# Attention with heads in two 64-row groups, its maxima's matmuls around the score pairs, their parts cut on GpSimd, and a value product in column pieces

### Which function is being tuned?

```python
x = x + attn_a(layernorm(x))
x = x + ffn(layernorm(x))
x = x + attn_b(layernorm(x))
x = x + ffn(layernorm(x))
...
# both attentions: 16 heads of 8 features, causal
scores = einsum('bhqd,bhkd->bhqk', q, k) / sqrt(8)
scores = where(tril, scores, -inf)
ctx = einsum('bhqk,bhkd->bhqd', softmax(scores, -1), v)
```

### What does the change do?

The nine products are split into six large and three small ones. Two heads share a tile: one lies on partitions 0 to 47, the other on 64 to 111. Maxima are made of the large products alone, with a causal mask added by two matmuls of 64 rows; scores take two matmuls each, one for the large products and one for the small ones with the maximum's rows. Of the up to two banks of maxima that go with a pair of scores, one stands before it and one behind it, in different row groups. Reductions write partial maxima that one further reduction joins; GpSimd cuts them, one matmul turns them in `st`, and ScalarE copies them out. The turned output goes through `st` and a copy too. The value product is split at column 256. The parts on the partitions cost more stores in the projection.

```diff
+ROWG = 2
+SLOTS = HG // ROWG
 GROUPS = B * (H // HG)
 QB = S // P
 CH = 512
 PARTS = 3
-ROWS = PARTS * PARTS * HD
-MROW = 96
 VW = 32
+LARGE = [(0, 2), (1, 1), (2, 0), (0, 1), (1, 0), (0, 0)]
+SMALL = [(1, 2), (2, 1), (2, 2)]
+LROWS = len(LARGE) * HD
+SROWS = len(SMALL) * HD
+MROW = SROWS
+AROWS = LROWS
...
+def pieces(u):
+    _, n = unit_cols(u)
+    return [(0, 256), (256, n)] if n > 256 else [(0, n)]
...
+    for half in range(2):
+        if half:
+            steps += [("past", half, i, s) for i in range(4) for s in range(SLOTS)]
+        steps.append(("across", half, None, None))
+        steps += [("below", half, None, s) for s in range(SLOTS)]
+        steps += [("diagonal", half, None, s) for s in range(SLOTS)]
...
+BANKS = ROWG * len(STEPS)
+LOW_BANKS = ROWG * sum(half == 0 for _, half, _, _ in STEPS)
...
+        w = (u - LAG) % NU
+        scores = 0.83 * unit_cols(u)[1]
+        product = 2.0 * unit_cols(w)[1]
+        first = 0.0 if w in (0, LAST[0] + 1) else product * (pieces(w)[0][1] / unit_cols(w)[1])
+        time += [time[-1] + scores + first, time[-1] + 2 * scores + product]
+    order, given = [], 0
+    for u in range(NU):
+        w = (u - LAG) % NU
+        made = [("product", w, i) for i in range(len(pieces(w)))]
+        items = []
+        for pair in range(SLOTS):
+            goal = min(BANKS, round(BANKS * time[2 * u + pair + 1] / (0.95 * time[-1])))
+            n = min(ROWG, goal - given)
+            items.append(("scores", pair, tuple(range(given, given + n))))
+            given += n
+            if pair == 0 and w not in (0, LAST[0] + 1):
+                items.append(made.pop(0))
+        items += made
+        if u == 0:
+            items.append(("turn", 1, 0))
+        if u == 5:
+            items.append(("turn", 0, 1))
...
+    for large, q, kk, n in ((True, "qL", "kL", LROWS), (False, "qS", "kS", SROWS)):
+        for r in range(ROWG):
+            rows = slice(64 * r, 64 * r + n)
+            cols = slice(half * CH, (half + 1) * CH)
+            for dst, dram in ((k[q][par][rows, half, :, :], k[q + "_dram"]), (k[kk][par][rows, :, cols], k[kk + "_dram"])):
+                sp.dma_start(dst, bass.AP(dram.tensor, (g * HG + r) * n * S + half * CH,
+                                          [[S, n], [ROWG * n * S, SLOTS], [1, CH]])).then_inc(loaded[half][par], 16)
...
-                sp.dma_start(q_dram[seq, :, :, cols], parts[2 * c % 4][:]).then_inc(stored[0][c % 2], 16)
-                sp.wait_ge(third_done, 2 * c + 2)
-                for x, part, n, place in K_STORES:
-                    sp.dma_start(k_dram[x, seq, :, place:place + n, cols],
-                                 parts[(2 * c + 1) % 4][:, part:part + n, :]).then_inc(stored[1][c % 2], 16)
+                for s, names in enumerate((("qL", "qS"), ("kL", "kS"))):
+                    sp.wait_ge(third_done, 2 * c + s + 1)
+                    for name, runs in zip(names, PLACES[s]):
+                        for row, slot, n in runs:
+                            sp.dma_start(k[name + "_dram"][seq, :, row:row + n, cols],
+                                         parts[(2 * c + s) % 4][:, slot:slot + n, :]).then_inc(stored[s][c % 2], 16)
...
-                for a in range(PARTS):
-                    dst = qT[par][MROW + a:MROW + a + 1, half, :, :]
-                    sp.dma_start(dst.rearrange("o h (i q) -> o (h i) q", q=P),
-                                 mneg[:, a, :]).then_inc(m_loaded, 16)
+                n = PARTS * SLOTS * 4
+                for r in range(ROWG):
+                    dst = qS[par][64 * r + MROW:64 * r + MROW + PARTS, half, :, :]
+                    sp.dma_start(dst.rearrange("a s (i q) -> a (s i) q", q=P),
+                                 mrow[half][n * r:n * (r + 1), :]).then_inc(m_loaded, 16)
...
+            def cut_max(n, half):
+                parts = cut[half]
+                pool.wait_ge(joined, n + 1)
+                nc.gpsimd.tensor_tensor(parts[:, :, 0, :], mx[half][:], zero[:], ALU.add).then_inc(chain, 1)
+                pool.wait_ge(chain, 3 * n + 1)
+                nc.gpsimd.tensor_tensor(rest[:], mx[half][:], parts[:, :, 0, :], ALU.subtract).then_inc(chain, 1)
+                pool.wait_ge(chain, 3 * n + 2)
+                nc.gpsimd.tensor_tensor(parts[:, :, 1, :], rest[:], zero[:], ALU.add).then_inc(chain, 1)
+                pool.wait_ge(chain, 3 * n + 3)
+                nc.gpsimd.tensor_tensor(parts[:, :, 2, :], rest[:], parts[:, :, 1, :], ALU.subtract).then_inc(cut_done, 1)
...
+            def copy_max(n, half, at, bank):
+                act.wait_ge(st_ready, at + 1)
+                if not (isinstance(n, int) and n < 2):
+                    act.wait_ge(m_loaded, NM * (n - 1))
+                nc.scalar.activation(mrow[half][:], st[bank][0:MPARTS, 0, 0:P], ACT.Copy).then_inc(st_free, 1)
...
+                nc.scalar.activation(turned_o[c][:].rearrange("p i h w -> p (i h w)"), st[bank][:, 0, :],
+                                     ACT.Copy).then_inc(st_free, 1)
...
+            def max_bank(par, n, at, bank):
+                what, half, i, s = STEPS[n // ROWG]
+                r = n % ROWG
+                if not (isinstance(at, int) and at < RING):
+                    pe.wait_ge(ring_free, at - RING + 1)
+                rows, all64 = slice(64 * r, 64 * r + LROWS), slice(64 * r, 64 * r + 64)
+                q, kk, out = qL[par], kL[par], ring[bank]
+                first = half * CH
+                if what == "past":
+                    last = nc.tensor.matmul(out[:], q[rows, half, s, i * P:(i + 1) * P], kk[rows, s, 0:CH],
+                                            start=True, stop=True)
+                elif what == "across":
+                    for t in range(SLOTS):
+                        last = nc.tensor.matmul(out[:, 256 * t:256 * (t + 1)], q[rows, half, t, 2 * P:3 * P],
+                                                kk[rows, t, first:first + 2 * P], start=True, stop=True)
+                elif what == "below":
+                    nc.tensor.matmul(out[:, 0:P], q[rows, half, s, P:2 * P], kk[rows, s, first:first + P],
+                                     start=True, stop=True)
+                    last = nc.tensor.matmul(out[:, P:CH], q[rows, half, s, 3 * P:4 * P],
+                                            kk[rows, s, first:first + 3 * P], start=True, stop=True)
+                else:
+                    tiles = out[:].rearrange("p (t k) -> p t k", t=4)
+                    mask = k["mask"][all64, :].unsqueeze(1)
+                    nc.tensor.matmul(tiles, k["pick"][all64, 0, :], mask.broadcast_to([64, 4, P]),
+                                     start=True, stop=False, skip_group_check=True)
+                    nc.tensor.matmul(tiles[:, :, 64:P], k["pick"][all64, 1, :], mask[:, :, 0:64].broadcast_to([64, 4, 64]),
+                                     start=False, stop=False, skip_group_check=True)
+                    for b, t in enumerate(POSITIONS):
+                        last = nc.tensor.matmul(tiles[:, b, :], q[rows, half, s, t * P:(t + 1) * P],
+                                                kk[rows, s, first + t * P:first + (t + 1) * P],
                                                 start=False, stop=True, skip_group_check=True)
                 last.then_inc(ring_ready, 1)
...
+                nc.tensor.matmul(st[bank][0:MPARTS, 0, 0:P], cut[half][:].rearrange("p r a x -> p (r a x)"),
+                                 k["ident_bf"][:], start=True, stop=True).then_inc(st_ready, 1)
...
+            def scores(par, u, s, at, bank, before, after, lead):
                 c, j = UNITS[u]
                 q0, n = unit_cols(u)
-                if not (first and u == 0):
-                    pe.wait_ge(exp_done, 2 * NU * g + 2 * u + pair - 1)
-                for h in range(2):
-                    hh = 2 * pair + h
-                    mm = nc.tensor.matmul(st[pair][:, h, 0:n], kT[par][0:MROW + PARTS, hh, j * P:(j + 1) * P],
-                                          qT[par][0:MROW + PARTS, c, hh, q0 - c * CH:q0 - c * CH + n], start=True, stop=True)
-                mm.then_inc(st_ready, 1)
-            def product(g, par, u, very_first):
-                c, j = UNITS[u]
-                q0, n = unit_cols(u)
+                keys, queries = slice(j * P, (j + 1) * P), slice(q0 - c * CH, q0 - c * CH + n)
+                before()
+                st_wait(at)
+                for r in (1 - lead, lead):
+                    rows = slice(64 * r, 64 * r + LROWS)
+                    nc.tensor.matmul(st[bank][:, r, 0:n], kL[par][rows, s, keys], qL[par][rows, c, s, queries],
+                                     start=True, stop=False, skip_group_check=True)
+                for r in (1 - lead, lead):
+                    rows = slice(64 * r, 64 * r + AROWS)
+                    last = nc.tensor.matmul(st[bank][:, r, 0:n], kS[par][rows, s, keys], qS[par][rows, c, s, queries],
```

(167 more changed lines are left out.)

316 lines of the change are left out of this document (144 added, 172 removed).

### What did one profiled run look like?

One profiled execution on the slowest core, in us unless ns is written; L12 is line 12 of the kernel. 1 busy time (PEld: TensorE's weight loads), 2 busy tenths in 40 slices (PEclk: granted clock), 3 DMA queues, 4 the chain that ended last, 5 costly groups with the idle time before them and its releaser, 6 DMA issues. The chain is left out here.

```text
span 1812.0 us, 37813 instructions
## 1 busy us (share of the span) xinstructions
PE 1525.7 (84%) x10732; PEld 849.7 (47%) x10733; DVE 1205.3 (67%) x3099; ACT 861.0 (48%) x1350; POOL 600.7 (33%) x793
## 2 busy tenths in 40 slices
PE   4599999999998659887377999999999976688871
PEld 2334444444443538777333344444444436487771
DVE  7688888888883862222296888888888838522223
ACT  2336666666666213332252566666666652233323
POOL 5302121111111127777442112121212123377774
PEclk9689999999999759999765899999999986599996
DMA  4831111111110101111365112111111101011115
GB/s 124 251 125 41 40 40 40 40 40 40 40 40 1 36 16 46 46 46 45 83 189 177 28 33 49 34 46 35 45 37 43 27 1 47 12 47 45 46 44 154
DMA packets 119052, 105.02 MB, mean 58 GB/s; under 512 B 18704, under 2 KB 114128, under 8 KB 118736
## 3 DMA queue, kind: packets, MB, share of 16 engines
q1 hardware_dynamic: 108944, 85.08, 17.2%
q0 software_dynamic: 9216, 18.89, 3.8%
q10 hardware_dynamic: 832, 0.33, 0.1%
HBM read 62.56 MB, written 40.89 MB: 57 GB/s over the span
## 5 line engine op out<-in xcount | busy, mean ns | idle before, releaser
L760 DVE TENSOR_REDUCE aa_mx<-aa_ring 128x1 f32<-128x512 f32 (+3 forms) x608 | 369.4, 654 | 65.7 <-PE aa_ring L660 40.5
L760 DVE TENSOR_REDUCE ab_mx<-ab_ring 128x1 f32<-128x512 f32 (+3 forms) x608 | 369.2, 653 | 63.2 <-PE ab_ring L660 39.0
L634 ACT ACTIVATE aa_prob<-aa_st 128x1024 f32<-128x1024 f32 (+3 forms) x384 | 290.6, 809 | 177.8 <-PE aa_st L688 177.3
L634 ACT ACTIVATE ab_prob<-ab_st 128x1024 f32<-128x1024 f32 (+3 forms) x384 | 290.5, 809 | 168.2 <-PE ab_st L688 167.7
L657 PE MATMUL aa_ring<-kT,qT 96*128 96x512 bf16 (+3 forms) x768 | 229.8, 340 | 13.3 <-PEq L321 8.7
L657 PE MATMUL ab_ring<-kT,qT 96*128 96x512 bf16 (+3 forms) x768 | 229.9, 340 | 12.4 <-PEq L321 7.7
L610 POOL TENSOR_SCALAR_AFFINE_SELECT aa_prob<-aa_prob 128x512 f32<-128x512 f32 x128 | 81.3, 635 | 409.7 <-ACT aa_prob L634 409.6
L610 POOL TENSOR_SCALAR_AFFINE_SELECT ab_prob<-ab_prob 128x512 f32<-128x512 f32 x128 | 81.3, 635 | 408.1 <-ACT ab_prob L634 408.0
L688 PE MATMUL aa_st<-qT,kT 99*128 99x512 bf16 (+3 forms) x768 | 179.5, 326 | 3.0 <-ACT aa_prob L634 1.9
L688 PE MATMUL ab_st<-qT,kT 99*128 99x512 bf16 (+3 forms) x768 | 179.7, 327 | 2.0 <-ACT ab_prob L634 1.9
L706 PE MATMUL aa_pv<-aa_prob,v 128*32 128x512 f32 (+3 forms) x1536 | 163.5, 498 | 1.2 <-POOL aa_prob L610 1.0
(11 more groups left out here) (295 smaller groups left out, 2404.5 us busy)
## 6 DMA issues: line engine op xcount, KB each, us to landing
qT<-q_parts SPq DMA_DIRECT2D x192, 96.0 KB
kT<-k_parts SPq DMA_DIRECT2D x192, 96.0 KB
k_parts<-pa_parts SPq DMA_DIRECT2D x16, 256.0 KB, 3.1
w<-in_w SPq DMA_DIRECT2D x2, 2048.0 KB, 11.8
xn_rows<-xn SPq DMA_DIRECT2D x8, 512.0 KB, 3.4
pb_y<-expert_rows SPq DMA_DIRECT2D x16, 256.0 KB, 3.5
k_parts<-pb_parts SPq DMA_DIRECT2D x16, 256.0 KB, 3.1
close_y<-expert_rows SPq DMA_DIRECT2D x16, 256.0 KB, 5.1
```

The lines of the kernel that those rows point to most:

```text
L634: nc.scalar.activation(prob[u % PBUF][:, 2 * pair:2 * pair + 2, 0:n], st[pair][:, :, 0:n], ACT.Exp, scale=SCALE).then_inc(exp_done, 1)
L760: nc.vector.tensor_reduce(dst, ring[bank][:, 0:per * keys].rearrange("p (h k) -> p h k", k=keys), AX.X, ALU.max).then_inc(ring_free, 1)
```

### How long did it take before?

| what | value |
|---|---|
| median of 3 runs | 1809.85 us (1809.34 to 1811.36) |
| span of the profiled execution | 1812.0 us |
| TensorE (PE) busy | 1525.7 us, 84% |
| VectorE (DVE) busy | 1205.3 us, 67% |
| ScalarE (ACT) busy | 861.0 us, 48% |
| GpSimd (POOL) busy | 600.7 us, 33% |
| DMA | 105.02 MB, mean 58 GB/s |

### Did it help?

New time over old: 1.034, so slower.

The changed kernel takes 1871.83 us (median of 4 runs, 1869.42 to 1879.98), the kernel before 1810.61 us (4 runs, 1809.34 to 1812.79). The ratio is 1.034 with a 95% interval of 1.032 to 1.036: slower, where 1750 us was forecast. The profiled execution spans 1867.7 us, against 1812.0 us before.

A forecast was written before the change was run, and what follows sets the result against it. TensorE was taken to bound the kernel, at 29.9 us a group of four heads. From 1809.85 us, 77 us came off over 32 groups and 20 us went on for stores: 1753, rounded to 1750 us, range 1675 to 1825.

The forecast's parts named there:

- TensorE sets the pace: In a steady group of four heads before the change, TensorE is busy 118.70 of 119.60 us over four groups, VectorE 102.68 us.
- The row groups run side by side: In scores, maxima and masks, matmuls in the two 64-row groups overlap, so 61,440 columns cost half of 26.4 us.
- Half of all 61,440 columns, 13.2 us, a gain of 4.4 us a group: Scores, maxima and masks on TensorE fall from about 17.6 us to 13.2 us a group, before costs given back.
- a floor of 24.5 us of work: VectorE's reductions, joins and normalising take an estimated 24.5 us, so a group can't fall much under 25 us.
- the 27.5 us behind the forecast: Time of a group of four heads after the change: 29.9 us before, less a gain of about 2.4 us.
- The pieces of the value product, 0.7 us a group for eight more pieces: Eight more pieces of value product on TensorE, each with a change costing 0.09 us, take back 0.7 us a group.
- The chain on GpSimd, which cuts the maxima into parts, ends in time: Cutting maxima on GpSimd moves work off VectorE and lengthens a chain that should end in time; no cost was put down.
- Stores, 20 us for six more stored parts in each projection: Stores in two projections grow from 12 to 18 parts, 6.3 MB more each, put down at 10 us each.
- The rival, no overlap at all and 2135 us,: Row groups don't overlap: TensorE gets 8.8 plus 0.7 us more in each of 32 groups, about 2135 us; slower given 0.18.

### Why was the prediction wrong?

The forecast was 1750 us: 77 us off in the attention loops (2.4 us in each of 32 groups of heads), 20 us on for stores. Measured were 1871.8 us, with 44 us more in the loops (1.3 us a group, 31.37 in place of 30.06 us) and 12.6 us more in the projections.

**TensorE sets the pace: right.** It is busy for 120.42 of 125.48 us in four groups after the change, at the full granted clock, and VectorE for 97.74 us.

**The row groups run side by side: right.** Six matmuls of 512 columns, three in each row group, take 0.75 us with the change to the value product in it, where 0.43 ns a column would make 1.3 us of them. This is also what the Trainium skill says in "TensorE: Matmul & The Clock Gate", Part 3 on row and column tiling: matmuls in different row groups run concurrently; the trace agrees, by that 0.75 us.

**Half of all 61,440 columns, 13.2 us, a gain of 4.4 us a group: this step failed.** The sum put the 40,960 columns of scores, maxima and masks before at 17.6 us, halved the 61,440 after, since two row groups share them, and gave 1.3 us back for pairs of scores with only one bank of maxima; 3.1 us were to be gained. In the traces scores, maxima and masks take TensorE 19.36 us a group before and 19.05 us after, so only 0.3 us were. But for that 1.3 us, the sum halved every column, as if a partner stood beside each and no matmul waited. Two parts of that were measured alone.

- Masks. 6,144 mask columns were put at half of 2.6 us, 1.3 us. With the mask matmuls left out the group fell from 31.37 to 29.10 us and the kernel from 1871.8 to 1802.1 us: they cost 2.27 us, closer to the 2.6 us of no overlap than to half of it. In a pair that starts with a masked bank the trace shows the score waiting 0.35 us, until the masks are through, though its own row group is free. The sum lacked about 1.0 us here.
- VectorE. It was taken only as a floor of 24.5 us of work, and the work is indeed 24.4 us. But TensorE waits for one of the three banks where maxima come close together and VectorE has just been normalising an output. With VectorE reducing only half of each bank the group fell by 1.41 us and the kernel to 1824.2 us; two pairs with three banks went from 2.12 to 1.40 us. Nearly all of the 1.41 us lies right behind the two places in a group where VectorE stops reducing for 0.90 and 0.60 us; whether it is the normalising or the small number of banks that would have to change was not tested. The sum had nothing for this. The Trainium skill has the general point in "TensorEngine Tiling (Array Packing)", PSUM Bottleneck: tiling makes TensorE faster, not the emptying of PSUM. This trace agrees: reducing a bank of 512 columns takes VectorE 0.68 us before and after.

With these, 3.1 - 1.0 - 1.4 leaves 0.7 us where 0.3 us were gained. The cause of the remaining 0.4 us stays open; the visible wait for ScalarE (0.27 us a group) may be part of it.

**The main cause** of the outcome is therefore that the overlap gained almost nothing net: the 50% more columns are streamed in about the time of the old ones (19.05 against 19.36 us a group), while masks with little beside them (2.27 us a group, 1.0 us more than counted) and the waits for VectorE (1.41 us, counted at nothing) take most of what was to be the gain. The value product's pieces and the turns then cost 1.6 us a group, which makes the group 1.3 us longer and not shorter. Without the masks, with half-width reductions and with GpSimd's cut made earlier, the kernel took 1752.5 us and a group 27.67 us, near the 27.5 us behind the forecast. That the numbers are so close is partly luck: the run leaves out the whole of the masks, not just their unshared half, and halves all the reductions, while the term for the pieces of the value product was too small.

**The pieces of the value product, 0.7 us a group for eight more pieces: too small, and not decisive.** Product and turns grew by 1.6 us a group, 0.46 us of it an idle wait for GpSimd. Yet with the product in one piece again the kernel took 1871.9 us, the same: the product gave back 1.45 us, and waits for ScalarE, GpSimd and VectorE took it. In this kernel the column split neither helps nor hurts.

**The chain on GpSimd, which cuts the maxima into parts, ends in time: wrong, and worth little.** TensorE idles 0.46 us a group for it, because GpSimd makes the last causal select first. With the cut put ahead of that select the wait was gone and the group fell by 0.09 us; ScalarE's wait took its place.

**Stores, 20 us for six more stored parts in each projection: right in kind, too large.** In the changed kernel the first maxima are 9.4 us late in the first layer and 3.2 us in the second, 12.6 us in all. The kernel before with six more stored parts in each projection took 12 us more, with delays of 9.9 and 3.2 us.

**The rival, no overlap at all and 2135 us,** was not what happened; a partial loss of the overlap was, and the forecast had no term for one.

### What carries over to other kernels?

When two row groups are to share TensorE, do not halve the sum of columns: pair the matmuls in program order and count each stretch in which one group has no partner, and each bank that the consumer has not yet emptied, above all where the consumer has other work to do in between. Helper matmuls such as masks belong in that sum at full price unless the order puts something beside them. An engine can be 20% idle on average and still cost time in the places where its work comes in bunches, and a wait taken away may only uncover the next one, so try each cost alone and then together.

### What did the runs show of the hardware?

- Matmuls did not all start in the order of the program. In the changed kernel the four 128-column matmuls of a masked bank stand ahead of the score in TensorE's order; the first starts at 301.92 us, the score in the other row group at 301.93 us, the other three from 301.98 to 302.09 us. The Trainium skill, "TensorE: Matmul & The Clock Gate", Part 3, says that matmuls are strictly first in, first out; the starts in this trace differ from that by 0.05 to 0.16 us. The score did not pass the two masks ahead of it, though its row group was free for 0.35 us.
- With the turn of the second half's maxima moved later, one idle wait of 2.18 us a group came with 6.2 us more a group (31.37 to 37.57 us): behind it the granted clock was 0.50 (1.2 GHz), and four groups ran at a mean of 0.86 in place of 1.00. The fall did not follow every such wait: with the masks left out and half reductions as well, the granted clock was 1.00 behind some waits of 2.17 us (186 to 192 us of that run) and 0.51 behind others (246 to 252 us). An idle wait of 0.63 us a group, with the product in one piece, left it at 1.00.
- A cut in four steps of 128x16 elements takes GpSimd 0.22 us for each and 0.30 us from start to start.
